# GpSimd fetches the second next tile ahead of the store of a finished one, and table work of layer 0's attentions stands in two places

### Which function is being tuned?

```python
xn = _layernorm(x)                                   # x: 4 x 1024 x 256
x = x + attention(xn) + experts(xn)                  # layer 0
xn = _layernorm(x)
x = x + linear_attention(xn) + channel_mix(xn)       # layer 1

def attention(x):                                    # causal, one head of 256
    w = softmax(where(causal, (x @ Wq) @ (x @ Wk).T / 16, -inf))
    return w @ (x @ Wv)

def experts(x):                                      # 8 experts, H = 1024, two per token
    gate = top2_normalized(softmax(x @ Wr + br))
    h = relu(einsum('bsd,edh->ebsh', x, W1) + b1)
    y = einsum('ebsh,ehd->ebsd', h, W2) + b2
    return einsum('ebsd,bse->bsd', y, gate)
```

### What was edited?

GpSimd's order becomes: fetch for tile n, then store tile n - 1. In the attentions the row comparison of a group is separated from its block comparison and stands ahead of the subtraction `turned_lo` of a later step; group 5 moves one step earlier. ScalarE copies the next sequence's rows in two halves, one in each of two steps, and VectorE waits for the half that it needs.

```diff
--- before.py
+++ after.py
@@ -261,7 +261,8 @@
 
             return 4 * (b - 1) + a if (b == 1 and a < 4) or (b == 2 and a < 3) else None
 
-        FOUND_AFTER = {(0, 5): 0, (1, 0): 1, (1, 1): 2, (1, 2): 3, (1, 3): 4, (1, 5): 5, (2, 1): 6}
+        BLOCKS_AFTER = {(0, 5): 0, (1, 0): 1, (1, 1): 2, (1, 2): 3, (1, 3): 4, (1, 4): 5, (2, 1): 6}
+        ROWS_AHEAD = {(1, 0): 0, (1, 1): 1, (1, 2): 2, (1, 3): 3, (1, 4): 4, (1, 5): 5, (2, 2): 6}
         assert len(GROUPS) == 7
 
         block = ctx.enter_context(nc.Block())
@@ -637,11 +638,10 @@
                     turned_hi(a)
                     if a == 0:
                         project_hi(b, [NPROJ - 1])
-                    if (b, a) in FOUND_AFTER:
-                        scale_tokens(FOUND_AFTER[b, a])
-                    if a == 1 and not last:
-
-                        act.activation(xh[:, (b + 1) % 2], xnT_early[:, :, (b + 1) * T:(b + 2) * T], ACT.Copy
+                    if (b, a) in BLOCKS_AFTER:
+                        scale_tokens(BLOCKS_AFTER[b, a])
+                    if a in (1, 2) and not last:
+                        act.activation(xh[:, (b + 1) % 2, a - 1], xnT_early[:, a - 1, (b + 1) * T:(b + 2) * T], ACT.Copy
                                        ).then_inc(xh_ready, 1)
                 if not last:
                     project_hi(b + 1, range(NPROJ - 1))
@@ -863,20 +863,26 @@
                 then(V.tensor_copy(row_in_block[:, :], part_of_slot[:, :]))
                 dve.wait_ge(numbers_ready, 3)
 
-            def find_rows(group):
+            def columns_of(group):
 
                 columns = GROUPS[group]
-                count, at, u = len(columns), slice(columns[0], columns[-1] + 1), group % 2
-
-                def spread(a, n):
-                    return a.unsqueeze(2).to_broadcast([P, count, n])
-
+                return len(columns), slice(columns[0], columns[-1] + 1)
+
+            def find_blocks(group):
+
+                count, at = columns_of(group)
                 if group > 0:
                     dve.wait_ge(tokens_scaled, group)
                 V.tensor_tensor(is_block[:, 0:count, :], number[:, 0:NB].unsqueeze(1).to_broadcast([P, count, NB]),
-                                spread(block_of_slot[:, at], NB), ALU.is_equal).then_inc(block_found, 1)
-                V.tensor_tensor(is_row[:, u, 0:count, :], number[:, :].unsqueeze(1).to_broadcast([P, count, P]),
-                                spread(row_in_block[:, at], P), ALU.is_equal).then_inc(row_found, 1)
+                                block_of_slot[:, at].unsqueeze(2).to_broadcast([P, count, NB]), ALU.is_equal
+                                ).then_inc(block_found, 1)
+
+            def find_rows(group):
+
+                count, at = columns_of(group)
+                V.tensor_tensor(is_row[:, group % 2, 0:count, :], number[:, :].unsqueeze(1).to_broadcast([P, count, P]),
+                                row_in_block[:, at].unsqueeze(2).to_broadcast([P, count, P]), ALU.is_equal
+                                ).then_inc(row_found, 1)
 
             def sum_tokens(group, bank):
 
@@ -932,7 +938,7 @@
                     op.then_inc(attended, 1)
 
                 def next_keys_lo(c):
-                    dve.wait_ge(xh_ready, b + 2)
+                    dve.wait_ge(xh_ready, 2 * b + c + 2)
                     op = V.tensor_tensor(xl[:, (b + 1) % 2, c, :], xnT_early[:, c, (b + 1) * T:(b + 2) * T],
                                          xh[:, (b + 1) % 2, c, :].bitcast(F32), ALU.subtract)
                     if c:
@@ -954,6 +960,8 @@
                     if first and a == 4:
                         tiles_of_experts()
                         parts_of_slots()
+                    if (b, a) in ROWS_AHEAD:
+                        find_rows(ROWS_AHEAD[b, a])
                     turned_lo(a)
                     if a == 0:
                         project_lo(b, [NPROJ - 1])
@@ -965,8 +973,8 @@
                         place_experts()
                     if first and a == 2:
                         rows_of_tokens()
-                    if (b, a) in FOUND_AFTER:
-                        find_rows(FOUND_AFTER[b, a])
+                    if (b, a) in BLOCKS_AFTER:
+                        find_blocks(BLOCKS_AFTER[b, a])
                     if last and a == 3:
                         tokens_of_rows()
                     if a in (2, 3) and not last:
@@ -1159,21 +1167,25 @@
 
         @block.gpsimd
         def _(pool):
-            def fetch_and_store(tile):
+            def fetch(tile):
                 later = tile.after_next()
                 if later is not None:
                     hold(pool, rows_turned, tile.j + 1, passed)
                     fetch_rows(pool, s, xn_rows, later)
+
+            def store(tile):
                 if not tile.is_last():
                     hold(pool, y_done, tile.j + 1, passed)
                     pool.dma_start(expert_out[ds(tile.row, tile.size), :].rearrange("(s p) d -> p s d", p=P),
                                    y[:, tile.parity, 0:tile.parts]).then_inc(y_stored[tile.parity], 16)
 
             fetch_rows(pool, s, xn_rows, ExpertTile(s, None, 1))
-            for lead in range(ExpertTile.LEAD):
-                fetch_and_store(ExpertTile(s, None, lead))
-            for n in range(3 * s.COUNTS[2]):
-                fetch_and_store(ExpertTile(s, (n // 6, n % 6)))
+            tiles = [ExpertTile(s, None, lead) for lead in range(ExpertTile.LEAD)]
+            tiles += [ExpertTile(s, (n // 6, n % 6)) for n in range(3 * s.COUNTS[2])]
+            for n, tile in enumerate(tiles):
+                fetch(tile)
+                if n > 0:
+                    store(tiles[n - 1])
             for u in range(2):
                 pool.wait_ge(y_stored[u], 16 * (MT // 2))
 
@@ -1432,7 +1444,7 @@
                         split2(tile, w + 2)
                     if later is None:
                         if w in (1, 2):
-                            dve.wait_ge(kh_ready, s.B - 1 + w)
+                            dve.wait_ge(kh_ready, 2 * s.B - 3 + w)
                             V.tensor_tensor(kl[:, :, key_half(w - 1)], s.xnT_last[:, :, key_half(w - 1)],
                                             kh[:, :, key_half(w - 1)].bitcast(F32), ALU.subtract).then_inc(kl_ready, 1)
                         continue
```

### Where does the old version spend its time?

The page is one execution under the profiler, slowest core; times in us unless marked ns, Lnnn a source line. Parts: engine busy times, 40 slices in busy tenths (PEclk is TensorE's granted clock), DMA queues, the critical chain, the costliest instruction groups (busy, mean ns, idle before and its releaser), DMA issues. The chain is left out here.

```text
span 934.7 us, 16932 instructions
## 1 busy us (share of the span) xinstructions
PE 862.1 (92%) x6067; PEld 769.6 (82%) x6067; DVE 690.9 (74%) x1306; ACT 524.0 (56%) x944; POOL 206.2 (22%) x215
## 2 busy tenths in 40 slices
PE   4998979889989898989998989699989999999998
PEld 3787969879979898988888888699878787978877
DVE  6788656566777868777777868567487989899874
ACT  5633444265556555646464646454458867686781
POOL 1000000130131313131213130310703527154202
PEclk9999989999999999999999999799999999999999
DMA  9302000083456565565747474632401212021101
GB/s 292 104 1 90 1 1 1 24 270 134 147 189 203 189 199 190 197 215 172 252 135 253 151 252 164 224 119 63 102 18 29 64 45 73 19 84 51 45 1 46
DMA packets 70770, 112.40 MB, mean 120 GB/s; under 512 B 7552, under 2 KB 55360, under 8 KB 70720
## 3 DMA queue, kind: packets, MB, share of 16 engines
q1 hardware_dynamic: 61584, 84.99, 27.4%
q0 software_dynamic: 9136, 26.75, 9.4%
HBM read 94.02 MB, written 17.69 MB: 120 GB/s over the span
## 5 line engine op out<-in xcount | busy, mean ns | idle before, releaser
L1322 ACT ACTIVATE h<-ps,b1T 128x512 f32<-128x512 f32 (+1 forms) x160 | 90.6, 589 | 150.6 <-PE ps L1186 148.0
L1184 PE MATMUL ps<-w2h,hh 128*128 128x256 f32 x568 | 165.1, 291 | 0.0
L1185 PE MATMUL ps<-w2l,hh 128*128 128x256 f32 x568 | 163.0, 287 | 0.0
L1186 PE MATMUL ps<-w2h,hl 128*128 128x256 f32 x568 | 162.8, 287 | 0.0
L1427 DVE TENSOR_TENSOR hl<-h,hh 128x512 fp32r<-128x512 f32 x124 | 85.5, 690 | 65.6 <-ACT hh L1326 59.6
L1184 PEld LDWEIGHTS ps<-w2h,hh 128*128 128x128 f32 x568 | 111.0, 195 | 2.5 <-DVE hl L1427 0.2
L1185 PEld LDWEIGHTS ps<-w2l,hh 128*128 128x128 f32 x568 | 111.1, 196 | 2.0
L1184 PE MATMUL ps<-xTh,w1h 128*128 128x512 f32 (+1 forms) x320 | 110.6, 346 | 2.4 <-DVE xTl L1369 2.4
L1186 PEld LDWEIGHTS ps<-w2h,hl 128*128 128x128 f32 x568 | 111.1, 196 | 0.0
L1185 PE MATMUL ps<-xTl,w1h 128*128 128x512 f32 (+1 forms) x320 | 110.6, 346 | 0.0
L1186 PE MATMUL ps<-xTh,w1l 128*128 128x512 f32 (+1 forms) x320 | 109.9, 344 | 0.0
(11 more groups left out here) (328 smaller groups left out, 2246.6 us busy)
## 6 DMA issues: line engine op xcount, KB each, us to landing
raw<-in_L_ffn_W SPq DMA_DIRECT2D x30, 1024.0 KB, 6.8
raw_odd<-in_L_ffn_W SPq DMA_DIRECT2D x28, 1024.0 KB
expert_out<-y POOLq DMA_DIRECT2D x11, 512.0 KB
shared<-in_L_ffn_b SPq DMA_DIRECT2D x9, 512.0 KB
b2row<-in_L_ffn_b SPq DMA_DIRECT2D x29, 128.0 KB, 7.3
x_acc<-in_L_attn_x SPq DMA_DIRECT2D x3, 1024.0 KB, 9.1
xn_rows<-raw SPq DMA_DIRECT2D x3, 1024.0 KB, 4.4
out<-x_acc SPq DMA_DIRECT2D x3, 1024.0 KB
```

The costliest lines, as they stand in the source:

```text
L1184: pe.matmul(out, ah, bh, start=start, stop=False, skip_group_check=True)
L1185: pe.matmul(out, ah, bl, start=False, stop=False, skip_group_check=True)
L1186: return pe.matmul(out, al, bh, start=False, stop=stop, skip_group_check=True)
L1322: op = act.activation(h32[:, at, cols], ps[:, slot, cols], ACT.Relu, bias=s.b1T[:, ds(e * HC + w * tile.chunks + n, 1)])
```

### How fast was the old version?

| | |
|---|---|
| time, median of 3 runs | 934.88 us |
| time of the profiled execution | 936.47 us |
| its span in the profile | 934.7 us |
| PE busy | 862.1 us (92%) |
| DVE busy | 690.9 us (74%) |
| ACT busy | 524.0 us (56%) |
| POOL busy | 206.2 us (22%) |

### What was predicted before the run?

The prediction took TensorE to bound the kernel in the expert stage and summed 934.9 - 25.0 (waits for rows) - 2 (attentions) = 908 us, with new waits and clock give-back about cancelling; range 899 to 920 us.

### What happened to the run time?

Run time went down by 3.3%.

| | before | after |
|---|---|---|
| time, median | 933.38 us (of 4 runs: 931.12, 931.88, 934.88, 4773.26) | 901.33 us (of 4 runs, 900.91 to 903.64) |
| time of the profiled execution | 936.47 us | 903.64 us |
| its span | 934.7 us | 901.9 us |
| PE busy | 862.1 us (92%) | 856.8 us (95%) |
| POOL busy | 206.2 us (22%) | 196.6 us (22%) |

The ratio is 0.9669, with a 95% interval from 0.9637 to 0.9702: faster by 3.3%, 32.05 us by the medians. The run of 4773.26 us is left out of the ratio; without it the median before is 931.88 us, and the difference 30.6 us.

A forecast was written before the change was run, and what follows sets the result against it.

The forecast's parts named there:

- The waits for rows go away as a whole: Experts: with the fetch first, gathers begin about 13 us earlier, so TensorE's eight waits for large-tile rows vanish, 25.0 us.
- The store is not pushed back by the fetch ahead of it: GpSimd in the experts: the store keeps its time, as the fetch is done by then; no size given.
- A new wait of 2 us in all: Experts: an engine close behind TensorE would cause new waits of perhaps 2 us in all.
- as much given back by the clock: Experts: clock that the stalls cost comes back, about as much as the new wait of perhaps 2 us.
- The sum of these: Experts: waits gone, new wait and clock give-back together leave a gain of 25.0 us.
- The attentions gain 2 us: Attentions: moved comparisons and the split copy together give 2 us.
- The reason given: Attentions: where VectorE is idle before the subtraction, the move hides the comparison, 1484 ns in six cases, 687 ns in the last.
- The other reason: Attentions: the split copy lets ScalarE reach the transposed probabilities sooner; no size of its own within the 2 us.
- The way to no gain: Attentions: VectorE has no idle time, seven comparisons delay the subtraction by 9.6 us, kernel 919.5 us; within 2% given 0.21.

### Why was the prediction right, and which terms were off?

The main cause: GpSimd's program order held back one fetch of three. The rows of the next large tile might have been fetched when TensorE had transposed ("turned") the rows of the one-block tile, but a store that waited for the large tile before stood ahead of that fetch. TensorE, the engine that bounds the experts, waited 25.0 us for those rows in eight waits of the profiled execution. With the new order alone the kernel took 906.5 instead of 930.8 us; with only the large tile's fetch moved ahead 907.6 us. That is 23 to 24 us; the attentions alone gave 5.3 us on the same chip. The prediction had 908 us, the measurement is 901.3 us.

Point by point:

- *The waits for rows go away as a whole, 25.0 us.* Shown: none is left in the trace after. The fetch was expected some 13 us earlier; it is issued from 253.6 us on, where it had been from 269.7, in a run whose table was ready 3.5 us sooner: 12.6 us. Before, the four gathers whose condition was met at 256 us began at 269.74, behind the store issued at 268.64.
- *The store is not pushed back by the fetch ahead of it.* Right: GpSimd stood idle 7.79 us ahead of it, waiting for VectorE's result.
- *A new wait of 2 us in all, and as much given back by the clock.* The second of these was mis-sized. The new wait was 1.5 us (0.6 to 2.2 us in the other profiles with this fetch ahead), but the clock gave back 6.4 us in the profiled pair, an estimate: in three rounds of the kernel before the granted clock fell from 1.00 to 0.50, after waits of 2.35 and 2.09 us and within one of 7.6 us, and TensorE worked at that level afterwards. None of the profiles with the large tile's fetch ahead shows a fall between 200 and 640 us. With TensorE kept at work through the same waits by extra transposes the trace had none either, but for the one long wait left, of 5.4 us. After the other five of the eight waits of before, one of 3.53 us among them, the clock stayed at 1.00. Over all runs on one chip the mean granted clock was 0.980 before and 0.989 with the new order alone, which fits a give-back of that size. Filling the waits raised it to 0.984 and drew the runs together, but left the median where it was (930.1 against 930.8 us), so what the clock alone is worth in the median is not settled; the extra transposes may have cost what it gave back.
- *The sum of these, 25.0 us in the experts.* By the medians the new order alone gave 24.3 us. If the clock gave more than forecast, the waits gave less than the 25.0 us of the profiled execution, which was slower than the median; so the nearness of the two numbers may in part be luck. This was not traced.
- *The attentions gain 2 us.* Mis-sized: alone they gave 5.3 us, with an interval from 1.8 to 8.5, and in the profiled pair the table was ready 3.5 us sooner. The reason given was half right. The comparison of 1.48 us stood ahead of the row maximum, which ScalarE needs for the softmax, whose result VectorE then subtracts. Now it runs while VectorE would wait for ScalarE, and three steps from one subtraction to the next fell from 7.6, 7.6 and 7.5 us to 6.7, 6.7 and 6.1 us. The other reason, that the copy in halves lets ScalarE reach the probabilities sooner, brought no gain that shows: with the copy whole again the kernel took 899.6 us, with halves 900.6 us on the same chip. The half saved 0.9 us in one step and cost 0.5 us in the next. That one block comparison also stands a step earlier was not tried by itself.
- *The way to no gain: the comparisons delay the subtraction by 9.6 us.* It did not come: VectorE still waited 0.4 to 2.0 us for ScalarE after each of the seven comparisons.

Not foreseen: 1.4 us are lost behind the experts in the profiled pair, with a wait of TensorE of 3.1 instead of 1.5 us and a low clock at 646 to 653 us. This belongs to the execution: in a second profile of the same kernel the wait is 1.4 us, no fall follows, and from the last one-block tile's bias sum to the end it takes 292.1 us, where before took 292.3 and the profiled execution after 293.7.

The kernel before varies more between occasions than the kernel after: 933.4 and 901.3 us on the first, 937.7 and 900.6 us on another. Why was not traced.

### What carries over to other kernels?

On an engine that only issues transfers, look at each issue for what it must wait for and for what stands ahead of it: here a store behind a late result held the large tile's fetch back by 12.6 us. The engine's idle time says nothing about that (GpSimd was busy for 22% here, before and after); the bounding engine's waits for a transfer do, and the start of the issue beside the time at which it was permitted gives the possible lead. On two engines that take turns, put free work behind the instruction that the other one waits for (the attentions alone gave 5.3 us); splitting an instruction in two brought nothing here (900.6 us in halves, 899.6 us in one piece), where 0.9 us saved in one step cost 0.5 us in the next.

### What did the runs show of the hardware?

- The length of a wait did not by itself decide whether the granted clock fell. In the trace before it fell after waits of 2.35 and 2.09 us, but not after others of 2.32 to 2.41 us, nor after one of 3.53 us. With the attentions alone it fell after 3.59, 2.37, 3.36 and 2.41 us and not after three of 2.37 to 2.41 us; each fall cost about 1.7 us of full-level work.
- The longest wait of the kernel before, 7.6 us, began with a late issue: VectorE had finished the last round's large tile at 587.2 us, and GpSimd issued its store at 589.73, though the round before had taken 0.6 us for the same (542.3 and 542.92). With the attentions alone it was as late (585.0 and 587.54). In both, the issue came 0.07 to 0.08 us after VectorE's next bias sum, that of the one-block tile, had ended (589.66 and 587.46), which in the other rounds it did not wait for. The profile names only the large tile's result as what GpSimd waited for; the cause is open.
